# A message-passing layer on one NeuronCore: a variance guard and a residual add change engine, and three call orders are rewritten

## The chip, the cores and the metric

The kernel runs on one core of a Trainium2 chip. The metric is the device time of one execution in microseconds (us). Work is issued on five in-order queues: TensorE (PE in the profile, with its weight loads as PEld), VectorE (DVE), ScalarE (ACT), GpSimd (POOL) and SyncE (SP, which only issues DMAs here). Each queue starts its instructions in the order in which the program lists them, and stands still at an instruction whose semaphores are not there yet.

## The reference, cut to what matters

There are 100,000 nodes of 64 channels and 25,000 edges sorted by destination.

```python
h = jnp.maximum(_layernorm(x, axis=-1), 0.0)
m = h @ weight[0]
msg = concatenate([m[dst] * ew, m[src] * ew, ea], -1) @ W_pre + b_pre
mean    = segment_sum(msg, dst) / deg
mean_sq = segment_sum(msg * msg, dst) / deg
mn, mx  = segment_min(msg, dst), segment_max(msg, dst)
std = jnp.sqrt(jax.nn.relu(mean_sq - mean * mean) + 1e-05)
...
out = concatenate([m, o_id, o_amp, o_att], -1) @ W_post + b_post
gi, gh = out @ W_ih.T + b_ih, h @ W_hh.T + b_hh
r, z = sigmoid(i_r + h_r), sigmoid(i_z + h_z)
n = tanh(i_n + r * h_n)
result = x + (1.0 - z) * n + z * h
```

Two lines matter here: the guarded standard deviation `std`, and the addition of `x` to the result.

## The kernel before, in words

**Two streams of work.** The dense stream computes every node as if it had no edge. The edge stream computes the last edge of each destination in full, and its rows are scattered over the dense result. The kernel makes 25 steps. Step i does block i of the dense stream (4096 nodes, four chunks of 1024; the last block has two chunks), the message half of edge block i (1024 edges, 8 tiles, in two halves), and the GRU half of edge block p = i-1. It also prepares block n = i+1. The steps are written out, and inside each step the order of calls on each engine is written by hand in a function `step` for DVE, ACT, PE, POOL and SP. There is no scheduler.

**The dense chunk c.** `scale_rows` (ACT, 8 small activations XN<-X) normalizes, `rows_in` (PE) transposes into the PSUM tile TIN, `take_h` (ACT) copies it with a Relu to HT, `gates` (PE, 4 gates of two recorded matmuls each) fills GATE, `gate_r`, `gate_z`, `gate_n` (ACT) are the three nonlinearities, and `reset_n`, `input_n`, `keep_old`, `take_new` (DVE) are the arithmetic between them. `rows_out` (PE) transposes the two halves ZH and ZN back into TOUT, and `add_x` (DVE) adds x into OUT.

**The edge block.** POOL's `gather` fetches 16 tiles of rows with indirect DMAs (10 in part 0, 6 in part 1) into one of four slots of XG. `edge_stats`, `centre_edges`, `weighted` (DVE) normalize; `turn_v` (PE) transposes into the PSUM tile EP and `take_v` (ACT) copies that to VTS; `messages` (PE) writes the messages into EP, `messages` (ACT) copies them and their squares to H; `scan` (DVE) makes running sums S and running extremes MX, one half of the block at a time. `means`, `squares_of_means` (ACT, M2), `variances` and `variances_up` (DVE) and `roots` (ACT, Sqrt in place in MST, then the Sqrt for the next block's norms, SD) make the statistics. One step later `post` (PE) multiplies them, `post_scaled` and `post_sum` (DVE) combine them into HO, `turn_ho` (PE) and `take_ho` (ACT) transpose that into HOT, and `edge_gates` (PE), `edge_gates_rz` (ACT, RZ), `edge_reset_n`, `edge_input_n` (DVE) and `edge_gate_n` (ACT, NG) are the GRU, in two halves. `edge_mix_less`, `edge_mix_times`, `edge_mix_plus` (DVE, in DG) mix, and `edge_residual` adds the gathered x and writes RES. SP's `park` copies RES to a spare buffer, and POOL's `scatter` writes its rows with 8 indirect DMAs.

**The single EP tile.** Messages, `post`, `turn_ho`, both halves of `edge_gates` and `turn_v` all use EP, so they follow each other. For instance `post` waits for the scans to have read the messages, `turn_ho(p)` for `post_sum(p)` (semaphore od_done; its other wait is for `keep_h` of a step earlier), `edge_gates(p, 1)` for the first `edge_input_n`, and the next `messages` for both copies of `take_v`.

**ScalarE's tables.** Sqrt needs another function table than Sigmoid and Tanh, so each step has two table loads around `roots`. All ACT instructions are recorded at line 940.

**POOL's step.** `gather(i+2, 0)`, then `scatter(i-2)`, then `gather(i+2, 1)`. The first waits for RES of block i-2, because it reuses that block's slot.

The instructions that the prediction counts, by their names in the profile: T<-GATE,DB,SR is `reset_n`; U<-T,GATE `input_n`; ZH `keep_old`; ZN `take_new`; OUT<-X,TOUT `add_x`; T<-EP,COEFS `post_scaled`; HO<-T,EP `post_sum`; MST<-S,SEG `means`.

Of the kernel before, what the change touches and what calls it, by code (L numbers as in the profile page):

```python
# [29 lines left out]
P = 128  # L30
# [9 lines left out]
TILES = 8  # L40
# [9 lines left out]
EPS = 1e-5  # L50
PARTS = 3
SLOTS = 4
AR = 5
PER_STEP = 14
assert LAST_TILES == TH
assert LAST_START <= STRIDE * (BLOCKS - 1) < NODES and EDGES <= EDGES_PADDED

# [55 lines left out]
def gnn_kernel(nc, x, gidx, keys, key_b, attr_r, by_row, by_channel, biases, b_pre, deg_hist, ident, out):  # L113
# [4 lines left out]
    with ctx:  # L118
# [6 lines left out]
        def sem(name):  # L125
# [141 lines left out]
            vt_done vt_copied qk_done qk_evac sums_scanned scan_done means_ready squares_ready v_ready std_ready  # L267
            o_done od_done t3_done t3_copied g_done sig_g gru_u tanh_g res_done
# [141 lines left out]
        def _(pool):  # L410
# [21 lines left out]
            def gather(b, part):  # L432
# [62 lines left out]
        def _(dve):  # L495
# [17 lines left out]
            def making(name, ins):  # L513
                chained(ins)
                made[name] = done[0]
# [135 lines left out]
            def variances(i):  # L651
                dve.wait_ge(q["squares_ready"], i.times(1, 1))
                e = slice(0, P * tiles_of(i))
                making("v", tt(MST[C:P, e], MST[C:P, e], M2[C:P, e], ALU.subtract))

            def variances_up(i):
                after("v")
                e = slice(0, P * tiles_of(i))
# [36 lines left out]
            def edge_residual(b, tiles=TILES):  # L695
                t = slice(0, tiles)
                if b.j is not None or b.off > 1:
                    dve.wait_ge(scattered[b.par], b.next(-2).pair(16 * TILES))
                    dve.wait_ge(q["parked_rows"], b.times(16, -16))
                after("dg")  # L700
                tt(RES[b.par][:, t, :], DG[:, t, :], XG[b.slot][:, t, 0, :], ALU.add).then_inc(q["res_done"], 1)

            def step(i, new=True, old=True):


                p, n = i.next(-1), i.next()
                done[0] = 0
                reset_n(i, 0)
                input_n(i, 0)
                if old:  # L710
                    add_x(p, 3)
                keep_old(i, 0)
                take_new(i, 0)
                scan(i, 0)
                scan(i, 1)
                keep_h(i)
                reset_n(i, 1)
                if new:
                    edge_stats(n)
                input_n(i, 1)  # L720
                if new:
                    row_stats(n, 0)
                keep_old(i, 1)
                take_new(i, 1)
                if old:
                    post_scaled(p)
                if new:
                    row_stats(n, 1)
                if old:
                    post_sum(p)  # L730
                means(i)
                if new:
                    row_stats(n, 2)
                reset_n(i, 2)
                variances(i)
                input_n(i, 2)
                variances_up(i)
                if old:
                    edge_reset_n(p, 0)
                keep_old(i, 2)  # L740
                if old:
                    edge_input_n(p, 0)
                if new:
                    row_stats(n, 3)
                add_x(i, 0)
                if new:
                    centre_edges(n)
                    rstd(n)
                    shifts(n)
                take_new(i, 2)  # L750
                if new:
                    weights(n)
                if old:
                    edge_reset_n(p, 1)
                    edge_input_n(p, 1)
                add_x(i, 1)
                if new:
                    weighted(n)
                reset_n(i, 3)
                input_n(i, 3)  # L760
                keep_old(i, 3)
                if old:
                    edge_mix_less(p)
                    edge_mix_times(p)
                take_new(i, 3)
                if old:
                    edge_mix_plus(p)
                add_x(i, 2)
                if old:
                    edge_residual(p)  # L770

            b0 = At(None, 0)
            for c in range(CHUNKS):
# [161 lines left out]
            edge_residual(last, LAST_TILES)  # L935

        @block.scalar
        def _(act):
# [102 lines left out]

            def step(i, new=True, old=True):
                p, n = i.next(-1), i.next()
                gate_n(i, 0)
                messages(i, 0)
                take_h(i, 1)
                messages(i, 1)
                scale_rows(i, 2)
                gate_z(i, 1)
                gate_r(i, 1)  # L1050
                take_h(i, 2)
                gate_n(i, 1)
                scale_rows(i, 3)
                gate_r(i, 2)
                if old:
                    take_ho(p)
                squares_of_means(i)
# [4 lines left out]
                gate_n(i, 2)  # L1062
                roots(i, new)
                gate_r(i, 3)
# [5 lines left out]
                if old:  # L1070
                    edge_gate_n(p, 0)
# [5 lines left out]
                if new:  # L1077
                    take_v(n)
                    gate_r(n, 0)
                    scale_rows(n, 1)  # L1080
                    gate_z(n, 0)

            roots(At(None, -1), cur=False)
# [19 lines left out]
        def _(pe):  # L1103
# [115 lines left out]
            def step(i, new=True, old=True):  # L1219
# [2 lines left out]
                rows_in(i, 1)  # L1222
                messages(i, 1)
                gates(i, 1)
                rows_in(i, 2)
                if old:
                    post(p, i)
# [3 lines left out]
                rows_in(i, 3)  # L1231
                if old:
                    edge_gates(p, 0)
                rows_out(i, 0)
                gates(i, 3, (0, 2))
                if old:
                    edge_gates(p, 1)
                rows_out(i, 1)
                gates(i, 3, (3, 1))
                rows_out(i, 2)  # L1240
                if new:
                    rows_in(n, 0)
                    turn_v(n)
                    gates(n, 0, (0, 2))
                    gates(n, 0, (3, 1))
                rows_out(i, 3)

            rows_in(At(None, 0), 0)
# [72 lines left out]
```

## Time and profile before

| | us |
|---|---|
| median of 3 runs | 967.31 (965.35 to 968.4) |
| the profiled execution's own time | 967.29 |
| its span | 965.6 |
| DVE busy | 862.2 (89%) |
| PE busy | 812.4 (84%) |
| ACT busy | 773.8 (80%) |
| POOL busy | 632.3 (65%) |

The span is the time from the first to the last recorded instruction. A share of busy time averages over a setup of about 90 us, 23 even steps and a tail. A step is best read in a stretch in the middle. In the timeline rows of the section below the first column is the start in us, the second the duration, and a bracket at the end tells how long the engine sat idle before and who ended it. An instruction's duration reaches beyond the start of the next one by about 0.1 us, since the engines are pipelined: what it occupies is the distance of the starts.

### The profile page before, as it was taken

The page shows a single profiled execution, that of the slowest core. Times are in us where ns is not written, and L with a number is a line of the kernel's source. Part 1 is how long each engine was busy: PE and PEld are TensorE (multiplying, and loading weights), DVE is VectorE, ACT ScalarE, POOL GpSimd, SP SyncE. Part 2 cuts the span into 40 slices and gives each one's busy share as a digit, 9 for nine tenths or more (in the row PEclk, how much of TensorE's full clock was granted, in tenths as well). Part 3 has the DMA queues.
Part 4 walks back from the last instruction along what each step waited for, and adds up shares of the span by engine and source line. Part 5 has one row for each costly group of instructions (what it writes and reads, how often), then busy time and mean ns, then how long its engine had stood idle before and what let it go on. Part 6 is the DMA issues. An engine that isn't in the chain of part 4 may idle for free. (4 is left out here: it accounts for less than half of the span.)

```text
span 965.6 us, 13488 instructions
## 1 busy us (share of the span) xinstructions
PE 812.4 (84%) x3801; PEld 503.8 (52%) x3801; DVE 862.2 (89%) x1746; ACT 773.8 (80%) x1602; POOL 632.3 (65%) x604
## 2 busy tenths in 40 slices
PE   1177889899999998998999998998999999999871
PEld 0034555555555555655655655655655555555550
DVE  4859799999999999999999999999999999999851
ACT  1178698889889889889889889889888988989930
POOL 5777136777767767776777777776777777762134
PEclk9999899999999999999999999999999999999996
DMA  4343432532542533543444444344354254252211
GB/s 134 76 143 94 157 111 82 185 123 83 188 124 85 188 125 100 174 125 117 158 124 134 142 138 142 121 157 142 103 181 131 88 189 126 86 189 86 98 60 36
DMA packets 45911, 121.74 MB, mean 126 GB/s; under 512 B 14738, under 2 KB 17752, under 8 KB 39694
## 3 DMA queue, kind: packets, MB, share of 16 engines
q1 hardware_dynamic: 27022, 102.82, 30.8%
q0 software_dynamic: 18816, 18.07, 8.2%
q8 instruction: 31, 0.51, 0.2%
q14 instruction: 42, 0.34, 0.1%
HBM read 82.23 MB, written 39.85 MB: 126 GB/s over the span
## 5 line engine op out<-in xcount | busy, mean ns | idle before, releaser
L439 POOL DMA_INDIRECT XG<-in_x,GIDX x392 | 405.1, 1033 | 200.8 <-issue 113.4
L1155 PE MATMUL GATE<-HT,DW 128*128 128x512 f32 x784 | 373.7, 614 | 30.1 <-ACT HT L940 25.7
L444 POOL DMA_INDIRECT out<-RES,FIRST_SIDX x196 | 223.1, 1138 | 114.3 <-issue 59.2
L940 ACT ACTIVATE XN<-X,SHIFT,RSTD 128x64 f32<-128x64 f32 x784 | 270.2, 434 | 0.6
L1155 PEld LDWEIGHTS GATE<-HT,DW 128*128 128x128 f32 x784 | 140.0, 194 | 189.3 <-issue 98.4
L940 ACT ACTIVATE NN<-U,DB 128x512 f32<-128x512 f32 x98 | 70.8, 722 | 80.7 <-DVE U L595 80.7
L1216 PE MATMUL EP<-SW,HOT 128*128 128x256 f32 x392 | 100.6, 379 | 0.0
L545 DVE BATCH_NORM_STATS2 STATS<-X 128x6 f32<-128x128 f32 x392 | 86.0, 286 | 8.9 <-DMA X<-in_x 8.9
L586 DVE SCALAR_TENSOR_TENSOR T<-GATE,DB,SR 128x512 f32<-128x512 f32 x98 | 73.1, 746 | 22.9 <-ACT SR L940 22.9
L1216 PEld LDWEIGHTS EP<-SW,HOT 128*128 128x128 f32 x392 | 74.8, 191 | 13.4
L1164 PEld LDWEIGHTS TOUT<-ID,ZH 128*128 128x128 f32 x392 | 45.1, 141 | 61.9 <-issue 57.1
L1197 PE MATMUL EP<-ROWP,MST 128*128 128x128 f32 x392 | 76.4, 277 | 0.8 <-DVE UG L678 0.8
L1198 PE MATMUL EP<-ROWP,MX 128*128 128x128 f32 x392 | 75.8, 275 | 0.0
L1164 PE MATMUL TOUT<-ID,ZH 128*128 128x128 f32 x392 | 60.1, 276 | 18.5 <-DVE OUT L622 18.5
L1144 PE MATMUL TIN<-ID,XN 128*128 128x128 f32 x392 | 61.9, 281 | 15.6 <-ACT XN L940 15.6
L595 DVE TENSOR_TENSOR U<-T,GATE 128x512 f32<-128x512 f32 x98 | 67.0, 684 | 7.8 <-DVE T L586 0.5
L940 ACT ACT_TABLE_LOAD x54 | 69.3, 1283 | 5.4 <-POOL ONE L420 4.5
L1144 PEld LDWEIGHTS TIN<-ID,XN 128*128 128x128 f32 x392 | 44.6, 141 | 51.1 <-ACT XN L940 28.8
L940 ACT ACTIVATE GATE<-GATE,DB 128x512 f32<-128x512 f32 x98 | 63.5, 647 | 9.7 <-PE GATE L1155 9.1
L611 DVE SCALAR_TENSOR_TENSOR ZN<-GATE,NN 128x512 f32<-128x512 f32 x98 | 67.1, 684 | 1.8 <-ACT NN L940 1.8
L604 DVE TENSOR_TENSOR ZH<-HT,GATE 128x512 f32<-128x512 f32 x98 | 66.5, 679 | 1.4 <-ACT GATE L940 1.3
L940 ACT ACTIVATE SR<-GATE,DB 128x512 f32<-128x512 f32 x98 | 66.8, 681 | 0.3
(169 smaller groups left out, 1329.5 us busy)
## 6 DMA issues: line engine op xcount, KB each, us to landing
SEG<-seg_rows SPq DMA_DIRECT2D x25, 1536.0 KB, 6.8
X<-in_x SPq DMA_DIRECT2D x24, 1024.0 KB, 7.6
out<-OUT SPq DMA_DIRECT2D x24, 1024.0 KB, 5.1
parked<-RES SPq DMA_DIRECT2D x25, 256.0 KB
XG<-in_x,GIDX POOLq DMA_INDIRECT x392
out<-RES,FIRST_SIDX POOLq DMA_INDIRECT x196
ATT<-attr_rows SPq DMA_DIRECT2D x75, 30.0 KB
attr_rows<-X SPq DMA_DIRECT2D x1, 750.0 KB
```

The costliest lines, as they stand in the source:

```text
L439: pool.indirect_dma_start(XG[b.slot][:, t, w, :], None, x, bass.IndirectOffsetOnAxis(GIDX[:, at:at + 1], 0)).then_inc(gathered[b.slot], 16)
L444: pool.indirect_dma_start(out, bass.IndirectOffsetOnAxis(index[:, at + t:at + t + 1], 0), results[:, t, :], None, bounds_check=bound, oob_ ...
L545: last = dve.bn_stats(STATS[:, k, :, :].rearrange("p w k -> p (w k)"), X[b.par][:, 2 * k:2 * k + 2, :].rearrange("p g c -> p c g"))
L586: making("t", stt(T[:, :], GATE[:, 2, :], DB[:, 2:3], SR[c % 2][:, :], ALU.add, ALU.mult))
L611: stt(ZN[c % 2][:, :], GATE[:, 1, :], 1.0, NN[c % 2][:, :], ALU.subtract, ALU.mult, reverse0=True)\
L940: return act.activation(out_, in_, func, **kw)
L1144: last = tr(TIN[:, P * k:P * k + P], XN[i.par][:, g:g + 2, :].rearrange("p g c -> p (g c)"), ID[:, :])
L1155: mm(GATE[:, g, :], DW[:, g, :], HT[c % 2][:, :], start=True, stop=True).then_inc(q["gates_done"], 1)
L1164: last = mm(TOUT[:, P * k:P * k + P], part[c % 2][:, P * k:P * k + P], ID[:, :], is_transpose=True, start=part is ZH and k == 0, stop=part ...
L1197: mm(EPT[:, t, :], MST[:, cols], OW1[:, 0:P], start=True, stop=False)
L1198: last = mm(EPT[:, t, :], MX[b.par][:, cols], OW2[:, 0:P], start=False, stop=True)
L1216: last = mm(EPW[:, t, :], HOT[:, cols], SW[:, :], start=False, stop=t % 2 == 1, skip_group_check=True)
```

## The change

On DVE `variances_up` goes: it raised the difference to at least 0 and added EPS. ACT now does a Relu on the same tile in place, waits for it by the new semaphore v_positive, and takes the Sqrt with EPS as a bias read from a tile. `edge_residual` goes from DVE too: POOL does that add in a new function `finish`, ahead of `gather(i+2, 0)`. It waits for mix_done, a new semaphore that `edge_mix_plus` raises. The calls of `step` are put in another order on DVE, ACT and PE.

```diff
-PER_STEP = 14
+PER_STEP = 12
@@ POOL
+            def finish(b, tiles=TILES):
+                t = slice(0, tiles)
+                pool.wait_ge(q["mix_done"], b.times(1, 1))
+                if b.off > 1:
+                    pool.wait_ge(scattered[b.par], b.next(-2).pair(16 * TILES))
+                    pool.wait_ge(q["parked_rows"], b.times(16, -16))
+                pool.tensor_tensor(RES[b.par][:, t, :], DG[:, t, :], XG[b.slot][:, t, 0, :], ALU.add)\
+                    .then_inc(q["res_done"], 1)
@@ POOL step
+                if ends:
+                    finish(i.next(-2))
                 if more:
                     gather(i.next(2), 0)
@@ POOL end
+            finish(before_last)
             scatter(before_last, final=True)
+            finish(last, LAST_TILES)
             scatter(last, final=True, tiles=LAST_TILES)
@@ DVE
-                making("v", tt(MST[C:P, e], MST[C:P, e], M2[C:P, e], ALU.subtract))
-            def variances_up(i):
-                after("v")
-                ts(MST[C:P, e], MST[C:P, e], 0.0, EPS, ALU.max, ALU.add).then_inc(q["v_ready"], 1)
+                tt(MST[C:P, e], MST[C:P, e], M2[C:P, e], ALU.subtract).then_inc(q["v_ready"], 1)
@@ DVE
             def edge_mix_plus(b, tiles=TILES):
+                wait(dve, q["res_done"], b.times(1))
-                making("dg", tt(DG[:, t, :], DG[:, t, :], NG[:, t, :], ALU.add))
-            def edge_residual(b, tiles=TILES): ...
+                tt(DG[:, t, :], DG[:, t, :], NG[:, t, :], ALU.add).then_inc(q["mix_done"], 1)
@@ ACT roots
-                    act_on(MST[C:P, e], MST[C:P, e], ACT.Sqrt).then_inc(q["std_ready"], 1)
+                    act_on(MST[C:P, e], MST[C:P, e], ACT.Relu).then_inc(q["v_positive"], 1)
+                    act.wait_ge(q["v_positive"], i.times(1, 1))
+                    act_on(MST[C:P, e], MST[C:P, e], ACT.Sqrt, bias=EPSC[C:P, 0:1]).then_inc(q["std_ready"], 1)
```

The new orders, as lists (i, p and n as above):

```
DVE: reset_n 0, add_x(p,3), keep_old 0, input_n 0, scan 0, take_new 0, scan 1, keep_old 1, reset_n 1,
     edge_stats(n), input_n 1, post_scaled(p), means, take_new 1, post_sum(p), keep_h, reset_n 2, input_n 2,
     variances, add_x 0, row_stats(n,0), edge_reset_n(p,0), row_stats(n,1..3), edge_input_n(p,0), keep_old 2,
     rstd(n), shifts(n), take_new 2, weights(n), centre_edges(n), add_x 1, reset_n 3, edge_reset_n(p,1),
     edge_input_n(p,1), input_n 3, keep_old 3, mix_less(p), take_new 3, weighted(n), add_x 2, mix_times(p), mix_plus(p)
ACT: messages 0, take_h 1, gate_n 0, messages 1, scale_rows 2, gate_z 1, gate_r 1, scale_rows 3, take_h 2,
     gate_n 1, gate_r 2, squares_of_means, take_ho(p), gate_n 2, gate_z 2, take_h 3, edge_gates_rz(p,0), roots,
     edge_gate_n(p,0), gate_r 3, edge_gates_rz(p,1), scale_rows(n,0), gate_z 3, take_h(n,0), edge_gate_n(p,1),
     gate_n 3, scale_rows(n,1), gate_r(n,0), take_v(n), gate_z(n,0)
PE:  messages 0, rows_in 1, messages 1, gates 1, rows_out 0, rows_in 2, post(p), gates 2, turn_ho(p), rows_in 3,
     edge_gates(p,0), rows_out 1, gates 3 (0,2), edge_gates(p,1), gates 3 (3,1), rows_in(n,0), rows_out 2,
     gates(n,0), turn_v(n), rows_out 3
```

## Rows read from the trace of the kernel before

**Rows 1.** The page's summary: busy us, share of the span, instructions by engine.
```profile
PE 812.4 (84%) x3801; PEld 503.8 (52%) x3801; DVE 862.2 (89%) x1746; ACT 773.8 (80%) x1602; POOL 632.3 (65%) x604
```
**Rows 2.** DVE's timeline: one period of chunk 3, and the slots of the edited parts.
```profile
483.02 0.75 DVE L586 SCALAR_TENSOR_TENSOR T<-GATE,DB,SR 128x512 f32<-128x512 f32 x1
...
488.22 0.69 DVE L701 TENSOR_TENSOR RES<-DG,XG 128x512 f32<-128x512 f32 x1
488.83 0.75 DVE L586 SCALAR_TENSOR_TENSOR T<-GATE,DB,SR 128x512 f32<-128x512 f32 x1
...
498.05 0.75 DVE L586 SCALAR_TENSOR_TENSOR T<-GATE,DB,SR 128x512 f32<-128x512 f32 x1 [0.39 <-ACT SR L940]
...
507.93 1.22 DVE L654 TENSOR_TENSOR MST<-MST,M 64x1024 f32<-64x1024 f32 x1 [0.43 <-ACT M L940]
...
509.90 0.69 DVE L659 TENSOR_SCALAR MST<-MST 64x1024 f32<-64x1024 f32 x1
510.62 0.42 DVE L673 TENSOR_TENSOR TG<-EP,RZ 128x256 f32<-128x256 f32 x1
...
518.43 0.75 DVE L586 SCALAR_TENSOR_TENSOR T<-GATE,DB,SR 128x512 f32<-128x512 f32 x1
```
**Rows 3.** PE's timeline of the same step.
```profile
489.36 1.02 PE L1186 MATMUL EP<-VTS,QW 128*128 128x512 f32 x2
490.22 0.38 PE L1187 MATMUL EP<-ATT,WAUG 128*128 128x512 bf16 x1
...
500.86 3.60 PE L1155 MATMUL GATE<-HT,DW 128*128 128x512 f32 x8
505.06 1.07 PE L1170 MATMUL EP<-ID,HO 128*128 128x128 f32 x8 [0.60 <-DVE HO L668]
...
507.70 1.03 PE L1216 MATMUL EP<-SW,HOT 128*128 128x256 f32 x4
```
**Rows 4.** PE's timeline up to the first message matmul of the next step.
```profile
519.93 3.77 PE L1155 MATMUL GATE<-HT,DW 128*128 128x512 f32 x8
523.87 0.63 PE L1164 MATMUL TOUT<-ID,ZH 128*128 128x128 f32 x4 [0.16 <-DVE OUT L622]
...
524.77 1.02 PE L1186 MATMUL EP<-VTS,QW 128*128 128x512 f32 x2
```
**Rows 5.** ACT's timeline of the same step.
```profile
490.43 0.72 ACT L940 ACTIVATE NN<-U,DB 128x512 f32<-128x512 f32 x1 [0.33 <-DVE U L595]
491.06 1.18 ACT L940 ACTIVATE H<-EP 64x512 f32<-64x512 f32 x2
...
493.96 2.76 ACT L940 ACTIVATE XN<-X,SHIFT,RSTD 128x64 f32<-128x64 f32 x8
...
497.90 0.60 ACT L940 ACTIVATE HT<-TIN 128x512 f32<-128x512 f32 x1
...
508.95 0.59 ACT L940 ACTIVATE RZ<-EP 128x512 f32<-128x512 f32 x1
...
510.64 1.28 ACT L940 ACT_TABLE_LOAD   x1
...
515.76 2.76 ACT L940 ACTIVATE XN<-X,SHIFT,RSTD 128x64 f32<-128x64 f32 x8
```
**Rows 6.** ACT's groups by form: busy us, mean ns, idle before.
```profile
L940 ACT ACTIVATE M<-MST 64x1024 f32<-64x1024 f32 x24 | 25.4, 1057 | 0.6
...
L940 ACT ACTIVATE NG<-UG 128x256 f32<-128x256 f32 x49 | 20.3, 414 | 1.5 <-DVE UG L678 1.5
```
**Rows 7.** POOL: its wait in this step, and a fill of its own.
```profile
489.18 0.94 POOL L439 DMA_INDIRECT XG<-in_x,GIDX  x1 [2.58 <-DVE RES L701]
...
L416 POOL MEMSET DW<- 128x512 f32 x1 | 0.5, 524 | 0.0
```
**Rows 8.** DVE's timeline of step 1, and POOL's of the tail.
```profile
109.83 0.88 DVE L545 BATCH_NORM_STATS2 STATS<-X 128x6 f32<-128x128 f32 x4 [2.70 <-DMA X<-in_x]
...
941.24 0.97 POOL L444 DMA_INDIRECT out<-RES,FIRST_SIDX  x1 [11.66 <-DVE RES L701]
```

More of the change, by code:

```diff
@@ L266, in gnn_kernel @@
             shift_ready xn_scaled norm_done h_kept parked_rows
-            vt_done vt_copied qk_done qk_evac sums_scanned scan_done means_ready squares_ready v_ready std_ready
-            o_done od_done t3_done t3_copied g_done sig_g gru_u tanh_g res_done
+            vt_done vt_copied qk_done qk_evac sums_scanned scan_done means_ready squares_ready v_ready v_positive std_ready
+            o_done od_done t3_done t3_copied g_done sig_g gru_u tanh_g mix_done res_done
             gathered0 gathered1 gathered2 gathered3 scattered0 scattered1
@@ L653, in variances @@
                 e = slice(0, P * tiles_of(i))
-                making("v", tt(MST[C:P, e], MST[C:P, e], M2[C:P, e], ALU.subtract))
-            def variances_up(i):
-                after("v")
-                e = slice(0, P * tiles_of(i))
-                ts(MST[C:P, e], MST[C:P, e], 0.0, EPS, ALU.max, ALU.add).then_inc(q["v_ready"], 1)
+                tt(MST[C:P, e], MST[C:P, e], M2[C:P, e], ALU.subtract).then_inc(q["v_ready"], 1)
             def post_scaled(b, tiles=TILES):
@@ L691, in edge_mix_plus @@
                 t = slice(0, tiles)
+                wait(dve, q["res_done"], b.times(1))
                 after("dg")
-                making("dg", tt(DG[:, t, :], DG[:, t, :], NG[:, t, :], ALU.add))
[L695 to L701, printed above, removed]
+                tt(DG[:, t, :], DG[:, t, :], NG[:, t, :], ALU.add).then_inc(q["mix_done"], 1)
             def step(i, new=True, old=True):
@@ L708, in step @@
                 reset_n(i, 0)
-                input_n(i, 0)
                 if old:
@@ L712, in step @@
                 keep_old(i, 0)
+                input_n(i, 0)
+                scan(i, 0)
                 take_new(i, 0)
-                scan(i, 0)
                 scan(i, 1)
-                keep_h(i)
+                keep_old(i, 1)
                 reset_n(i, 1)
@@ L720, in step @@
                 input_n(i, 1)
+                if old:
+                    post_scaled(p)
+                means(i)
+                take_new(i, 1)
+                if old:
+                    post_sum(p)
+                keep_h(i)
+                reset_n(i, 2)
+                input_n(i, 2)
+                variances(i)
+                add_x(i, 0)
                 if new:
                     row_stats(n, 0)
-                keep_old(i, 1)
-                take_new(i, 1)
                 if old:
-                    post_scaled(p)
+                    edge_reset_n(p, 0)
                 if new:
                     row_stats(n, 1)
[L729 to L732, printed above, removed]
                     row_stats(n, 2)
[L734 to L740, printed above, removed]
+                    row_stats(n, 3)
                 if old:
                     edge_input_n(p, 0)
+                keep_old(i, 2)
                 if new:
[L744 to L747, printed above, removed]
                     rstd(n)
@@ L752, in step @@
                     weights(n)
+                    centre_edges(n)
+                add_x(i, 1)
+                reset_n(i, 3)
                 if old:
@@ L755, in step @@
                     edge_input_n(p, 1)
[L756 to L759, printed above, removed]
                 input_n(i, 3)
@@ L763, in step @@
                     edge_mix_less(p)
-                    edge_mix_times(p)
                 take_new(i, 3)
-                if old:
-                    edge_mix_plus(p)
+                if new:
+                    weighted(n)
                 add_x(i, 2)
                 if old:
-                    edge_residual(p)
+                    edge_mix_times(p)
+                    edge_mix_plus(p)
             b0 = At(None, 0)
@@ L934, in _ @@
             edge_mix_plus(last, LAST_TILES)
-            edge_residual(last, LAST_TILES)
         @block.scalar
@@ L1043, in step @@
                 p, n = i.next(-1), i.next()
-                gate_n(i, 0)
                 messages(i, 0)
                 take_h(i, 1)
+                gate_n(i, 0)
                 messages(i, 1)
@@ L1050, in step @@
                 gate_r(i, 1)
+                scale_rows(i, 3)
                 take_h(i, 2)
                 gate_n(i, 1)
-                scale_rows(i, 3)
                 gate_r(i, 2)
+                squares_of_means(i)
                 if old:
                     take_ho(p)
-                squares_of_means(i)
+                gate_n(i, 2)
                 gate_z(i, 2)
@@ L1061, in step @@
                     edge_gates_rz(p, 0)
-                gate_n(i, 2)
                 roots(i, new)
+                if old:
+                    edge_gate_n(p, 0)
                 gate_r(i, 3)
@@ L1069, in step @@
                 gate_z(i, 3)
-                if old:
-                    edge_gate_n(p, 0)
                 if new:
@@ L1077, in step @@
                 if new:
+                    scale_rows(n, 1)
+                    gate_r(n, 0)
                     take_v(n)
-                    gate_r(n, 0)
-                    scale_rows(n, 1)
                     gate_z(n, 0)
@@ L1224, in step @@
                 gates(i, 1)
+                rows_out(i, 0)
                 rows_in(i, 2)
@@ L1233, in step @@
                     edge_gates(p, 0)
-                rows_out(i, 0)
+                rows_out(i, 1)
                 gates(i, 3, (0, 2))
@@ L1237, in step @@
                     edge_gates(p, 1)
-                rows_out(i, 1)
                 gates(i, 3, (3, 1))
+                if new:
+                    rows_in(n, 0)
                 rows_out(i, 2)
                 if new:
-                    rows_in(n, 0)
-                    turn_v(n)
                     gates(n, 0, (0, 2))
                     gates(n, 0, (3, 1))
+                    turn_v(n)
                 rows_out(i, 3)
```

## The prediction

> **What bounds the kernel now.** I read the page's summary first [rows 1]: VectorE is busy 89% of the span, the other engines less. A share over the whole span does not say what sets a step, so I went to the timelines of one step in the middle. `reset_n` of chunk 3 starts at 483.02 and at 518.43 [rows 2]: the period is 35.41 us. In it DVE sits idle twice, for 0.39 and 0.43 us [rows 2]. So DVE occupies about 34.6 of 35.41 us, and looks like the bound.
>
> But there is a second line of the same length, which hardly touches DVE. I followed the one EP tile and ScalarE's queue round a step, from the first message matmul to the same matmul one step later, 489.36 to 524.77, again 35.41 us [rows 3, 4]. Four links make it:
>
> 1. 489.36 to the start of `turn_ho` at 505.06: 15.70 us [rows 3]. Its end belongs to DVE, since `turn_ho` waited 0.60 us for `post_sum`.
> 2. `turn_ho`, `take_ho`, `edge_gates(p,0)`, to ScalarE's RZ at 508.95: 3.89 us [rows 3, 5].
> 3. RZ, table load, two Sqrt, table load, `gate_r` 3, RZ, and the eight XN of the next block, to 518.52 (515.76 + 2.76): 9.57 us [rows 5].
> 4. `rows_in`, `turn_v`, four gates, `rows_out` 3: 6.25 us [rows 3 to 5].
>
> The question is what taking work off DVE does to this line, as the edits add ScalarE work to link 3 and the new order changes links 1 and 4.
>
> **DVE's part.** `variances_up` held DVE from 509.90 to 510.62, 0.72 us, and `edge_residual` from 488.22 to 488.83, 0.61 us [rows 2]. Both go from each of the steps with an old block. The new order also puts something between `reset_n` and `input_n` in three chunks instead of two, worth about 0.2 us (an estimate: the second needs the first's result). DVE's demand falls from 34.6 to about 33.1 us a step. If DVE alone set the pace, the kernel would gain 2.3 us a step.
>
> **POOL's part.** POOL waited 2.58 us for RES in its step [rows 7], so its 24 indirect DMAs with their gaps take 35.41 - 2.58 = 32.8 us. The add comes in addition. The trace has no two-input instruction of POOL. The nearest row is a fill of a 128x512 tile, 0.52 us [rows 7]: one such pass is the lower end, three (two reads and a write) the upper, 1.6 us; I take two, 1.05 us. With a gap of 0.3 us POOL's demand is 34.2 us (33.7 to 34.7), still under 35.41. It lies beside DVE's step. Its users come late: the RZ write, which waits for res_done, comes some 19 us into the step, and the gathered rows have about as much room. If the cover went, each us of the add would cost a us per step.
> The Trainium skill (GPSIMD Engine Reference, section Performance versus the Vector engine) speaks against this part: it has a two-input fp32 add of 2048 elements at 4497 ns on GpSimd, about twice VectorE's time. A quarter of it, as an estimate from that page, is 1.12 us against the 0.69 us of the RES row [rows 2]; with it POOL's demand would be 34.3 us, and the time the same.
>
> **ScalarE's part, and the line, link by link.**
>
> Link 1. `messages`, now ahead of `gate_n` 0, no longer waits for it: the message matmuls were done at 490.60 and the copies started at 491.06, 0.46 us gained; `gate_n` then stands between them and XN for 0.66 us [rows 3, 5]. XN of chunk 2 so starts 4.60 - 0.46 + 0.66 = 4.80 us after the message matmul. From there two groups of XN, `gate_z` 1, `gate_r` 1 and `take_h` 2 follow. Before, XN to the end of HT took 498.50 - 493.96 = 4.54 us with one group [rows 5]; another is 2.66 us more, and 0.14 us of the old stretch was a wait for gates that the new order does not have. That gives 7.06 us, so HT of chunk 2 is there at 11.86. Then four gates, 3.60 us less 0.17 of overlap [rows 3], and PE is at `turn_ho` at about 15.40 (0.3 better than 15.70). By DVE's list `post_sum` is done by about 14.9, and the wait of 0.60 us is gone: here ScalarE's order, not DVE, now sets the start. Minus 0.30 us.
>
> Link 2. From `turn_ho` to the end of the gate matmuls is 508.73 - 505.06 = 3.67 us [rows 3]; RZ started 0.2 us late behind other work, and `gate_n` 2 and `take_h` 3 now fit ahead of it. 3.70 us, minus 0.19.
>
> Link 3. RZ to the table load was 1.69 us, with a `gate_n` in it [rows 5]. `gate_n` moves out, the Relu comes in. The nearest row is ScalarE's Square of the same tile half, 1.06 us [rows 6]; nearest bounds are 0.96 (its slot alone) and 1.15. Since Sqrt waits for the Relu's end, the whole counts: 0.50 + 1.06 + 0.05 = 1.61 us. Load to the end of XN stays 7.88 us [rows 5], plus 0.09 us for the bias read from a tile (0 to 0.1, an estimate from ScalarE's other forms), plus `edge_gate_n(p,0)`, moved in front of `gate_r` 3: 0.41 less the overlap, 0.30 us [rows 6]. Sum 9.88 us, plus 0.31. Relu needs no third load: HT is a Relu too and has none ahead of it [rows 5].
> The Trainium skill (ScalarE: Activation LUTs, section Rules for kernel authors) would leave a maximum or an add on VectorE. The rows agree in price: 0.72 us on DVE against 1.06 on ScalarE, and here the dearer one lies on the line that closes the step.
>
> Link 4. `rows_out` 2 moves from before `rows_in(n,0)` to behind it, where it holds PE ahead of the gates: plus 0.90 us [rows 4]. Before, 0.34 us stood between the last gate and `rows_out` 3 (519.93 + 3.77 - 0.17 = 523.53 to 523.87) for `add_x` [rows 4], now done earlier; and the gates ran 3.77 us instead of 3.60, for `take_new`. Of the two I take 0.45 us back. `turn_v` behind the gates changes nothing on PE, and its copies end about when `rows_out` 3 does. 6.70 us, plus 0.45.
>
> Sum: 15.40 + 3.70 + 9.88 + 6.70 = 35.68 us against 35.41, plus 0.27 us a step. The ends of the small terms make it 35.45 to 35.95. The 1.3 to 1.5 us that DVE loses become waits on DVE, at `scan` 0, at `keep_old` 1 and 3, at `edge_reset_n(p,0)` and at `mix_less`.
>
> **Outside the even steps.** In step 1 DVE waited 2.70 us for X at `row_stats(n,0)` [rows 8]; that call comes some 7 us later now: minus 2.7 us. In the tail the Relu (half a tile, 0.6 us) and `edge_gate_n` (0.3 us) stand in ScalarE's way to the last RES but one, and POOL scatters without a break from 941.24 to the end [rows 8], so both adds of POOL count, about 0.4 us more than DVE's for the first and 0.9 us (with its gap) for the second: plus 2.3 us.
>
> Over 23 even steps: 23 x 0.27 = 6.2 us; 6.2 - 2.7 + 2.3 = +5.8 us. The profiled execution took 967.29 us in all, 1.7 beyond its span, and the median is 967.31, so the difference counts from there: **973 us**. The bounds of the line give 968.1 (23 x 0.04) to 979.3 (23 x 0.54).
>
> **Rivals.** 0.3% (2.9 us) is about what a measurement of this kernel tells from no change; per step that is 0.13 us.
>
> *Same.* The line's links cancel: 35.41 to 35.55 us. For it: four links of both signs, each uncertain by 0.1 us. 965 to 970 us.
>
> *Faster.* The line is shorter than I have it, by a step of PE or ScalarE that overlaps where I put one behind the other (rows_out 2 under the wait for HT, the table load under the Relu). From 0.4 us below my sum the kernel gains, down to where POOL holds at 34.2 us: 23 x (35.41 - 34.2) = 28 us, 939 us; halfway 953. For it: DVE had only 0.8 us idle, and that is what was relieved. Against it: the links are sums of rows of queues that run in order.
>
> *Slower by more.* A wait that I count as covered is not: `post` starts behind both `rows_in` 2 and the last scan, and these two are within 0.2 us of each other. If DVE's scans come 0.5 us late, at the first copies of H, each step costs 0.5 us more: 985 us.
>
> **Chances.** The forecast line, 969.9 to 979: 0.42. Same: 0.22. Faster: 0.26. Slower by more: 0.10. Part of the forecast line's lower bound is already in Same. So faster 0.26, same 0.22, slower 0.52. The range for 8 in 10 reaches halfway down the faster rival and over most of the slower one: 952 to 982 us; the likeliest case alone has 969 to 979.
>
> **What the profile after would show.** A period of 35.55 to 35.95 us; DVE busy near 830 us with idle time of 2 to 3 us a step; `turn_ho` started by ScalarE's HT and not by `post_sum`; a Relu of 1.06 us between RZ and the table load, still two loads a step; POOL's add near 1.05 us and POOL's wait for mix_done near 1.4 us. A period under 35.2 us, or a POOL that never waits, makes the forecast wrong.

## The result: 7% slower, and the profile after

The changed kernel takes 1038.51 us (median of 4 runs, 1035.24 to 1042.71) against 967.86 for the kernel before: ratio 1.074, 95% interval 1.069 to 1.078, 71 us more. The prediction had 973 us, with 952 to 982 for its range: slower was right, the size was off by a factor of twelve.

The page of the changed kernel, its summary and its row of the granted clock; they answer to [rows 1].
```profile
span 1033.5 us, 13486 instructions
...
PE 825.0 (80%) x3751; PEld 531.0 (51%) x3801; DVE 840.1 (81%) x1696; ACT 838.4 (81%) x1651; POOL 657.9 (64%) x629
...
PEclk9999999999899999899998999998999899999886
```
DVE fell by 22 us of busy time and ACT rose by 65. The Relu accounts for some 25 of these 65 (24 x 1.05 us). The group of table loads shows what else: 78 of them, 31 us more than in the kernel before, which has 54, two a step. First the row after, then the row before:
```profile
L935 ACT ACT_TABLE_LOAD x78 | 100.1, 1283 | 5.8 <-POOL ONE L420 4.5
```
```profile
L940 ACT ACT_TABLE_LOAD x54 | 69.3, 1283 | 5.4 <-POOL ONE L420 4.5
```
ScalarE's timeline around `roots` in one step shows where the third stands (start us, duration us); it answers to [rows 5].
```profile
496.24 0.60 ACT L935 ACTIVATE RZ<-EP 128x512 f32<-128x512 f32 x1 [0.27 <-PE EP L1213]
496.86 1.05 ACT L935 ACTIVATE MST<-MST 64x1024 f32<-64x1024 f32 x1
497.93 1.28 ACT L935 ACT_TABLE_LOAD   x1
499.22 1.14 ACT L935 ACTIVATE MST<-MST,EPSC 64x1024 f32<-64x1024 f32 x1
500.39 0.36 ACT L935 ACTIVATE SD<-STATS,EPSC 128x48 f32<-128x48 f32 x1
500.77 1.28 ACT L935 ACT_TABLE_LOAD   x1
502.06 0.42 ACT L935 ACTIVATE NG<-UG 128x256 f32<-128x256 f32 x1
502.50 1.28 ACT L935 ACT_TABLE_LOAD   x1
503.79 0.69 ACT L935 ACTIVATE SR<-GATE,DB 128x512 f32<-128x512 f32 x1
504.38 0.59 ACT L935 ACTIVATE RZ<-EP 128x512 f32<-128x512 f32 x1
504.86 2.75 ACT L935 ACTIVATE XN<-X,SHIFT,RSTD 128x64 f32<-128x64 f32 x8
```
The Relu stands where it was expected and brings no load. But the new order puts NG, a Tanh, first behind the two Sqrt. The load placed for it brings a table without Sigmoid, and the next instruction, SR, is a Sigmoid: another load. In the kernel before a Sigmoid (SR) came first behind the load, and the same table served the Tanh (NG) too, with no load in between:
```profile
513.40 1.28 ACT L940 ACT_TABLE_LOAD   x1
514.69 0.69 ACT L940 ACTIVATE SR<-GATE,DB 128x512 f32<-128x512 f32 x1
...
518.98 0.42 ACT L940 ACTIVATE NG<-UG 128x256 f32<-128x256 f32 x1
```

TensorE waits for the XN behind all this. Its timeline in the same step, and then the same transposes and gates some steps earlier:
```profile
507.66 0.66 PE L1141 MATMUL TIN<-ID,XN 128*128 128x128 f32 x4 [3.59 <-ACT XN L935]
...
509.02 3.68 PE L1152 MATMUL GATE<-HT,DW 128*128 128x512 f32 x8
```
```profile
275.41 1.11 PE L1141 MATMUL TIN<-ID,XN 128*128 128x128 f32 x4 [3.59 <-ACT XN L935]
...
278.02 4.93 PE L1152 MATMUL GATE<-HT,DW 128*128 128x512 f32 x8
```
The same work takes 1.11 instead of 0.66 us and 4.93 instead of 3.68. The next two rows sum up each stretch, from the transposes to the next step's first message matmul. They give its start and end and its length, then the busy time (and number of instructions) of PE, PEld, DVE, ACT and POOL, then the granted clock as a share of 2.4 GHz (here 1.00 and 0.71), and last what the DMAs did:
```profile
507.66:514.32 6.66, 6.66 (x37) 4.54 (x37) 5.62 (x8) 6.36 (x16) 1.67 (x3) 1.00 0.05 10
```
```profile
275.41:284.57 9.16, 9.16 (x37) 6.25 (x37) 5.67 (x8) 6.36 (x16) 4.35 (x5) 0.71 0.05 11
```
In the second the clock stood at its lower level, 1.2 GHz, until about 281, after TensorE had waited 3.59 us. It had waited just as long in the first and kept 2.4 GHz. This stretch costs 2.5 us. Taken from message matmul to message matmul, the steps of the changed kernel last 37.42 us where all of it is at full clock (12 of 24; the first two of them take 37.6 and 37.8), and 38.7 to 40.0 us where the clock falls inside, mostly in two steps in a row, a long low stretch and then a shorter one. The mean of the last 22 is 38.4, against 35.4 in the kernel before, in which the clock stays up in all even steps. "Even" here means steady, one step like the next, and not every second one.

The line that the prediction summed can be read off the full-clock step. The message matmul is at 476.89 and at 514.32, and `turn_ho` starts at 492.57:
```profile
476.89 1.12 PE L1183 MATMUL EP<-VTS,QW 128*128 128x512 f32 x2
```
```profile
492.57 1.04 PE L1167 MATMUL EP<-ID,HO 128*128 128x128 f32 x8
...
514.32 1.12 PE L1183 MATMUL EP<-VTS,QW 128*128 128x512 f32 x2
```

| link | before | predicted | measured |
|---|---|---|---|
| 1, messages to turn_ho | 15.70 | 15.40 | 15.68 |
| 2, turn_ho to RZ | 3.89 | 3.70 | 3.67 |
| 3, RZ to the end of XN | 9.57 | 9.88 | 11.37 |
| 4, XN to the next messages | 6.25 | 6.70 | 6.71 |
| sum | 35.41 | 35.68 | 37.43 |

So 1.5 of the 1.75 us that the sum lacks are link 3, and the clock comes on top. `turn_ho` starts without a wait, so it no longer waits for `post_sum`, as forecast.

POOL's add takes 1.27 us where 1.05 was expected, and POOL waits 4.68 us for it: no bound.
```profile
513.80 1.27 POOL L449 TENSOR_TENSOR RES<-DG,XG 128x512 f32<-128x512 f32 x1 [4.68 <-DVE DG L702]
```

### The profile page after: what moved, and what is told of

It reads as the page before. It is cut to its first block and busy times, and to the rows that moved or that the text cites. A ratio compares the mean times of both kernels' runs of the same rounds, so it can differ in the third digit from the quotient of the medians.

```text
span 1033.5 us, 13486 instructions
## 1 busy us (share of the span) xinstructions
PE 825.0 (80%) x3751; PEld 531.0 (51%) x3801; DVE 840.1 (81%) x1696; ACT 838.4 (81%) x1651; POOL 657.9 (64%) x629
## 5 line engine op out<-in xcount | busy, mean ns | idle before, releaser
L454 POOL DMA_INDIRECT out<-RES,FIRST_SIDX x196 | 217.8, 1111 | 72.6 <-issue 58.9
L1152 PEld LDWEIGHTS GATE<-HT,DW 128*128 128x128 f32 x784 | 146.8, 198 | 182.9 <-issue 114.1
L1141 PE MATMUL TIN<-ID,XN 128*128 128x128 f32 x392 | 67.4, 299 | 97.6 <-ACT XN L935 96.3
L449 POOL TENSOR_TENSOR RES<-DG,XG 128x512 f32<-128x512 f32 (+1 forms) x25 | 31.1, 1245 | 165.4 <-DVE DG L702 165.4
L1141 PEld LDWEIGHTS TIN<-ID,XN 128*128 128x128 f32 x392 | 48.3, 151 | 130.5 <-ACT XN L935 105.3
L559 DVE BATCH_NORM_STATS2 STATS<-X 128x6 f32<-128x128 f32 x392 | 81.2, 282 | 6.5 <-DMA X<-in_x 6.5
L636 DVE TENSOR_TENSOR OUT<-X,TOUT 128x512 f32<-128x512 f32 x98 | 67.0, 684 | 19.9 <-PE TOUT L1161 17.9
L935 ACT ACTIVATE H<-EP 64x512 f32<-64x512 f32 x98 | 57.6, 588 | 23.0 <-remote 22.4
L652 DVE TENSOR_TENSOR_SCAN S<-SEG,S,H 128x512 f32<-128x512 f32 x48 | 61.7, 1285 | 12.1 <-ACT H L935 12.1
```

What stands on the lines that cost most here:

```text
L454: pool.indirect_dma_start(out, bass.IndirectOffsetOnAxis(index[:, at + t:at + t + 1], 0), results[:, t, :], None, bounds_check=bound, oob_ ...
L559: last = dve.bn_stats(STATS[:, k, :, :].rearrange("p w k -> p (w k)"), X[b.par][:, 2 * k:2 * k + 2, :].rearrange("p g c -> p c g"))
L636: tt(OUT[:, groups, :].rearrange("p g c -> p (g c)"), X[i.par][:, groups, :].rearrange("p g c -> p (g c)"), TOUT[:, :], ALU.add).then_inc( ...
L935: return act.activation(out_, in_, func, **kw)
L1141: last = tr(TIN[:, P * k:P * k + P], XN[i.par][:, g:g + 2, :].rearrange("p g c -> p (g c)"), ID[:, :])
L1152: mm(GATE[:, g, :], DW[:, g, :], HT[c % 2][:, :], start=True, stop=True).then_inc(q["gates_done"], 1)
```

## The experiments

The theory (A): the third table load is most of what the line lacks, and the longer wait that it gives TensorE brings the clock down. The rival (B): POOL's add and DVE's two-input instructions hold each other up, or the reordering as such costs the time. Times are medians, ratios are against the kernel before on the same chip, with 95% intervals. "Period" is the step at full clock, from message matmul to message matmul.

**1. A one-column Sigmoid ahead of the Tanh.**
```diff
                 roots(i, new)
+                act_on(SPARE[:, :], ONE[:, :], ACT.Sigmoid)
                 if old:
                     edge_gate_n(p, 0)
```


> The changed kernel with one ScalarE instruction more: a Sigmoid of one column into a spare tile, between the two Sqrt and the first edge_gate_n of a step. Nothing else moves. Theory A (the changed order puts a Tanh first behind the Sqrt, which brings a table that has no Sigmoid, so that a third load of 1.28 us stands in ScalarE's queue on the line that closes the step, and makes TensorE wait long enough for its clock to fall now and then): two loads a step (54 in all), a period of about 36.3 us instead of 37.4, no stretch at half clock, and 23 x 1.1 = 25 us plus the some 20 us of the clock less: 990 to 996 us. Rival B (GpSimd's add and VectorE's two-input instructions hold each other up, or the reordering itself costs the 70 us): the table load hides behind other waits and the time stays above 1025 us.

1016.73 us, ratio 1.052 (1.049 to 1.055). 54 loads.
```profile
497.64 1.28 ACT L936 ACT_TABLE_LOAD   x1
498.94 0.20 ACT L936 ACTIVATE SPARE<-ONE 128x1 f32<-128x1 f32 x1
499.05 0.40 ACT L936 ACTIVATE NG<-UG 128x256 f32<-128x256 f32 x1
499.35 0.67 ACT L936 ACTIVATE SR<-GATE,DB 128x512 f32<-128x512 f32 x1
```
One step runs wholly at full clock: 36.11 us, 1.3 us under 37.42, as A has it. But all other even steps last 37.5 to 37.7 us with a mean clock of 0.95. So A's first half holds and its second was too simple: TensorE's wait is now 2.27 us, shorter than 3.59, and the clock falls in nearly every step instead of in every second. Of 45 expected microseconds 22 came.

**2. edge_gate_n(p,0) behind gate_r 3.**
```diff
                 roots(i, new)
-                if old:
-                    edge_gate_n(p, 0)
                 gate_r(i, 3)
+                if old:
+                    edge_gate_n(p, 0)
```


> The changed kernel with one call moved on ScalarE: edge_gate_n(p,0) behind gate_r 3 instead of in front of it, so that a Sigmoid comes first behind the Sqrt. Theory A: two loads a step, period 37.4 - 1.3 = 36.1 us, no clock fall, 985 to 992 us, some 2 to 3% above the kernel before: what the other links of the line cost (the Relu, rows_out 2). The prediction's own sum for this line, 35.7 us, would give 973. Rival B: above 1025 us.

1017.18 us, ratio 1.052 (1.049 to 1.055); 55 loads (the one above 54 stands in the tail, where no `gate_r` 3 comes ahead of the Tanh). Every even step lasts 37.6 us at a mean clock of 0.95. TensorE's timeline has the wait, and right behind it transposes and gates that are slow again (1.03 and 4.47 us against 0.60 and 3.68):
```profile
502.10 0.67 PE L1141 MATMUL TIN<-ID,XN 128*128 128x128 f32 x4 [2.17 <-ACT XN L935]
502.59 1.03 PE L1161 MATMUL TOUT<-ID,ZH 128*128 128x128 f32 x4
503.42 1.06 PE L1161 MATMUL TOUT<-ID,ZN 128*128 128x128 f32 x4
504.27 4.47 PE L1152 MATMUL GATE<-HT,DW 128*128 128x512 f32 x8
```

**3. The kernel before, with that one call moved the wrong way.**
```diff
                 roots(i, new)
+                if old:
+                    edge_gate_n(p, 0)
                 gate_r(i, 3)
...
                 gate_z(i, 3)
-                if old:
-                    edge_gate_n(p, 0)
```


> The kernel before with one call moved on ScalarE: edge_gate_n(p,0) directly behind the two Sqrt. Theory A: 78 table loads instead of 54, and since ScalarE's link sets the pace there too, 23 x 1.3 = 30 us more: 995 to 1000 us, more if TensorE's clock falls. If VectorE's busy time sets the pace of the kernel before, as its share of 89% suggests, the third load is partly hidden: 970 to 985 us.

1016.63 us, ratio 1.052 (1.049 to 1.055), 78 loads. Full-clock steps last mostly 36.9 to 37.1 us, 1.6 us more than before, and about every second step falls to 0.95 or 0.96 of the clock and 37.7 to 38.1 us. One call moved ahead of four others costs 50 us in a kernel that is otherwise unchanged. The load's full 1.3 us and the 0.3 us of the moved Tanh show although DVE is the busiest engine: the line through ScalarE did set the pace of the kernel before.

**4 to 6. The two edits in the old order: both, POOL's add alone, the guard alone.**
```diff
 POOL step:  +finish(i.next(-2))      in front of gather(i.next(2), 0)    (experiments 4 and 5)
 DVE step:   -edge_residual(p)                                            (experiments 4 and 5)
 DVE step:   -variances_up(i)                                             (experiments 4 and 6)
 ACT roots:  +Relu, Sqrt with bias=EPSC                                   (experiments 4 and 6)
```


> Both edits (Relu and root with bias on ScalarE, residual add on GpSimd) in the order of calls of before. The line round the step gets the Relu and the bias, 1.15 us more, and gets back up to 0.6 us where it waited for VectorE (post_sum, add_x): 975 to 992 us. If VectorE's work sets the pace it is faster than before, near 940 us, since VectorE loses 1.3 us a step. Two table loads a step in either case.

> The kernel before with the residual add on GpSimd alone; guard and order as before. The line round the step gets no ScalarE work and loses part of its waits for VectorE (post_sum 0.6 us, add_x 0.3 us), while GpSimd's add costs 1.27 us beside 32.8 us of its DMAs: 0 to 0.6 us a step faster, 953 to 967 us. If the 32 us of the run with both edits come from GpSimd's add, it is near 990 us.

> The kernel before with the guard on ScalarE alone (Relu, Sqrt with bias). If the Relu is what lengthens the line in the run with both edits: a full-clock period of 36.2 to 36.5 us, stretches at half clock as there, 985 to 1000 us. If VectorE's freed 0.7 us outweighs it: 950 to 965 us.

| run | us | ratio | full-clock period |
|---|---|---|---|
| both edits | 998.56 | 1.034 (1.031 to 1.036) | 36.17 |
| POOL's add alone | 957.38 | 0.992 (0.990 to 0.994) | 34.99 |
| guard alone | 999.28 | 1.035 (1.033 to 1.036) | 36.57 |

The guard on ScalarE costs 1.16 us a step at full clock, the Relu and the bias by themselves, although DVE gets 0.7 us back; with the clock's falls it makes 33 us. POOL's add gains 0.42 us a step: rival B's first half is refuted. This one edit alone is the fastest kernel of the study. The two prices add up: 1.16 - 0.42 = 0.74 us against the 0.76 us of both edits together (36.17 - 35.41); the run with both has 0.95 of the clock in 11 of its last 22 steps.

Where the 0.42 us come from can be read at the head of the step. In the kernel before, `edge_residual` ran on DVE right ahead of `reset_n` 0, and `gate_n` 0 waited 0.33 us for `input_n` 0; the copies of the messages to H started 1.70 us after the message matmul [rows 3, 5]. With POOL's add `gate_n` 0 waits for nothing and the copies start after 1.28 us (485.42 - 484.14), while `turn_ho` still waits 0.59 us for `post_sum`:
```profile
484.80 0.74 ACT L944 ACTIVATE NN<-U,DB 128x512 f32<-128x512 f32 x1
485.42 1.20 ACT L944 ACTIVATE H<-EP 64x512 f32<-64x512 f32 x2
```
```profile
484.14 1.02 PE L1190 MATMUL EP<-VTS,QW 128*128 128x512 f32 x2
...
499.44 1.06 PE L1174 MATMUL EP<-ID,HO 128*128 128x128 f32 x8 [0.59 <-DVE HO L682]
```

ScalarE's timeline in the guard's run has the guard's price:
```profile
487.85 1.05 ACT L934 ACTIVATE MST<-MST 64x1024 f32<-64x1024 f32 x1
488.92 1.28 ACT L934 ACT_TABLE_LOAD   x1
490.22 1.15 ACT L934 ACTIVATE MST<-MST,EPSC 64x1024 f32<-64x1024 f32 x1
```
From the Relu's start to the load 1.07 us, and 1.15 instead of 1.06 for the Sqrt.

**7, 8. Work for TensorE in its wait.**
```diff
             def rows_in(i, c):
                 ...
-                pe.wait_ge(q["xn_scaled"], i.times(CHUNKS, c + 1))
                 wait(pe, q["td_copied"], i.times(CHUNKS, c))
+                if c == 0 and i.off > 1:
+                    for k in range(14):            # 8 in the second kernel
+                        mm(TIN[:, 0:P], ID[:, :], ID[:, :], start=True, stop=True)
+                pe.wait_ge(q["xn_scaled"], i.times(CHUNKS, c + 1))
```


> The changed kernel with 14 matmuls of no use (identity by identity into TIN, overwritten by the transposes that follow) in the stretch in which TensorE waits 3.6 us for XN of the next block, so that it has work there. The third table load stays. If the half-clock stretches come from TensorE's idle time there: none is left, every period is 37.4 us, and the time falls by 23 x 0.9 = 20 us to 1015 to 1022 us. If the clock falls for another reason (load of the whole chip, time since the start), the steps at 39.9 us stay and the time is 1038 us or more.

> The changed kernel with edge_gate_n(p,0) behind gate_r 3 (no third load) and 8 such matmuls in the wait of 2.2 us. It was at half clock for part of every step, with a period of 37.6 us. If idle time brings the clock down: full clock in all steps, a period of 36.0 to 36.1 us, 980 to 986 us. What is then left above 967 is the cost of the line itself, 0.6 us a step, against 0.27 in the prediction.

With the third load: 1013.66 us, ratio 1.050 (1.048 to 1.052), every even step 37.43 us at full clock. Without it: 983.68 us, ratio 1.019 (1.016 to 1.021), every even step 36.00 us at full clock. Both are as theory A has them. In the second, TensorE's rows:
```profile
484.68 1.95 PE L1140 MATMUL TIN<-ID 128*128 128x128 f32 x16
487.01 0.66 PE L1144 MATMUL TIN<-ID,XN 128*128 128x128 f32 x4 [0.38 <-ACT XN L935]
```
The fillers do nothing but keep TensorE busy, and 25 and 33 us go (against the changed kernel and against experiment 2). So it is TensorE's idle time in this wait that brought the clock down, not the load of the chip or the time since the start.

At full clock the second kernel has both edits and the new order, without the third load: 36.00 us against 36.17 us for both edits in the old order (experiment 4). So the reordering as such costs nothing at full clock, and rival B's second half is refuted there. Without fillers the new order does cost time, through the clock: 1017.18 us (experiment 2) against 998.56.

**9. rows_out 2 back in front of rows_in(n,0), on top of 2, without fillers.**
```diff
-                if new:
-                    rows_in(n, 0)
                 rows_out(i, 2)
                 if new:
+                    rows_in(n, 0)
```


> The changed kernel with edge_gate_n(p,0) behind gate_r 3, and on TensorE rows_out 2 back in front of rows_in(n,0), as in the kernel before. rows_out 2 then runs in TensorE's wait for XN instead of behind it: the line is shorter by up to 0.9 us less what it covered of the wait for HT (0.8 us, of which turn_v no longer takes its share, since turn_v comes behind the gates): the prediction had 0.45 us for it, but with turn_v behind it may give back nothing. The wait that brings the clock down shrinks from 2.2 to 1.3 us. If that is short enough, full clock, a period of 35.2 to 36.0 us, 965 to 983 us; if not, half-clock stretches stay and it is above 990 us.

1003.35 us, ratio 1.037 (1.035 to 1.039). At full clock the period is 36.00 us, exactly that of experiment 8: there the call's place on TensorE is worth nothing. Its 0.9 us come back as two waits, 1.14 us ahead of the transposes and 0.69 us behind them for HT. The clock is up in 10 steps and down in 14, in runs of about five. The 14 us that it is faster than experiment 2 come with the clock: there it was down in every step (37.6 us), here ten steps are at 36.00.

**10. The guard back on VectorE, with fillers, on top of 8.**
```diff
                 variances(i)
+                variances_up(i)
                 add_x(i, 0)
```


> The changed kernel with edge_gate_n(p,0) behind gate_r 3 and 8 useless matmuls in TensorE's wait, as in the run that had a period of 36.00 us, and with the guard back on VectorE, directly behind variances. If the Relu and the bias stand on the line in this order too, 1.1 us a step go: period 34.9 us, 957 to 960 us. If VectorE's 0.7 us more a step binds here, the period stays at 35.5 us or more.

983.38 us, ratio 1.017 (1.015 to 1.019), period 36.08: no gain. The first expectation is refuted, and VectorE's work as such is not the reason either: it sits idle five times in a step, for 0.4 to 0.6 us each. ScalarE's timeline shows why:
```profile
479.18 1.05 ACT L941 ACTIVATE MST<-MST 64x1024 f32<-64x1024 f32 x1
481.40 0.36 ACT L941 ACTIVATE SD<-STATS,EPSC 128x48 f32<-128x48 f32 x1 [1.17 <-DVE STATS L559]
481.78 1.28 ACT L941 ACT_TABLE_LOAD   x1
```
The Relu and the bias, 1.16 us, are gone, and in their place ScalarE stands 1.17 us for the norms' statistics, which the new order computes late on VectorE; in experiment 8 it did not wait there. A second line of the same length lay behind the first.

**11. GpSimd's add, new order, Sigmoid first, rows_out 2 ahead, guard on VectorE.** The edits of 2, 9 and 10 together, no fillers:
```diff
 ACT:  edge_gate_n(p, 0) behind gate_r(i, 3)
 PE:   rows_out(i, 2) in front of rows_in(n, 0)
 DVE: +variances_up(i) behind variances(i)
 ACT: -Relu, -bias of the Sqrt
```

> What is left of the change when its three costly parts are undone: GpSimd's add and the new order, with edge_gate_n(p,0) behind gate_r 3, rows_out 2 in front of rows_in(n,0), and the guard on VectorE. No useless matmuls. Sum of the parts: 36.00 - 1.1 - 0 to 0.45 us = 34.5 to 34.9 us a step at full clock, 945 to 957 us, faster than the kernel before; GpSimd's own 34.7 us a step (32.8 + 1.3 + gaps) is the floor. If its wait of 1 to 2 us still brings the clock down, 965 us or more.

981.04 us, ratio 1.014 (1.012 to 1.016), period 36.02, full clock in all even steps without fillers (TensorE's waits for XN and HT are 0.74 and 0.69 us there). SD waits here too, 27.0 us in 23 steps. The expected 945 to 957 us were missed: the sum of the parts, 34.5 to 34.9, fell with experiment 10.

**12. The same with the statistics sooner.**
```diff
                 post_sum(p)
-                keep_h(i)
                 reset_n(i, 2)
                 input_n(i, 2)
                 variances(i)
+                row_stats(n, 0)
                 variances_up(i)
                 add_x(i, 0)
-                row_stats(n, 0)
                 edge_reset_n(p, 0)
...
                 edge_input_n(p, 0)
+                keep_h(i)
                 keep_old(i, 2)
                 rstd(n)              # with a wait for keep_h, which reads RSTD
```


> The run before this one (GpSimd's add, new order, Sigmoid first, rows_out 2 ahead, guard on VectorE; 36.02 us a step) with row_stats of the next block sooner on VectorE: keep_h goes behind edge_input_n(p,0), row_stats(n,0) between variances and its guard. In that run ScalarE's Sqrt of the norms waited 1.6 to 1.8 us a step for the last row_stats, which it did not do with the guard on ScalarE. If that wait is what swallowed the 1.1 us that the guard's return to VectorE should have given: it falls to about 1.0 us, the period to 35.3 to 35.5 us, 963 to 970 us. If something else holds the step at 36.0 us, the wait shrinks and the period stays.

968.98 us, ratio 1.003 (1.002 to 1.004), period 35.51 us. SD's wait went from 27.0 to 15.4 us in 23 steps, 0.50 us a step, and the period fell by 0.51. (In most steps the wait was 1.1 us and is 0.6 us now; the 1.6 to 1.8 us of the expectation are those of single steps.)
```profile
ACT SD L942 <- DVE STATS L559: 15.4, 23, 1.9
```
That wait is what swallowed the guard's return: the half of it that is gone came back in full, and 0.6 us a step are left. The run also shows that the new order, with its faults undone, is no better than the old one: 969 us against 957 for the old order with POOL's add.

## Why the prediction was wrong, point by point

**The 71 us.** Experiments 7 and 8 split them, by medians, within an us: 1038.5 to 1013.7 is TensorE's clock, 25 us; 1013.7 to 983.7 is the third table load, 30 us; 983.7 to 966.6 is the rest of the line, 17 us. The prediction had the last term alone, at 6 us. Of the 0.59 us a step in it the experiments give the parts: 1.16 for the guard on ScalarE (6), minus 0.42 for POOL's add (5), minus some 0.17 for the new order (8 against 4).

**What bounds the kernel before: right.** The prediction named a line through ScalarE and TensorE as long as DVE's work. Experiment 3 shows the line (a load on it shows in full) and experiment 5 shows DVE on it too: relieving DVE by 0.61 us gave 0.42. But DVE's place on it was not the one that the prediction named. The wait for `post_sum` stayed at 0.59 us; what went was the wait of `gate_n` 0 at the head of the step.

**Link 3: the step that failed.** "Relu needs no third load" is true of the Relu, and was the wrong question. The change moves `edge_gate_n(p,0)` in front of `gate_r` 3, and the prediction charged its 0.30 us without asking what the first function behind the Sqrt decides. Among its signs it had "still two loads a step". There are three, which is 1.3 us a step and, by experiments 7 and 8, 30 us in all. The rest of link 3 came out: without the third load it is 9.95 us (experiment 8) against 9.88. The kernel before gave the hint only in reverse: its load behind SD is followed by a Sigmoid, and its Tanh instructions need no other.
The Trainium skill (ScalarE: Activation LUTs, section Table sets: the hidden batching unit) lists Tanh both in the set of Exp and in that of Sigmoid, and says to order calls by set. The traces agree with both: with Tanh first there are 78 loads, with a Sigmoid of one column in front of it 54, and no load stands between that Sigmoid and the Tanh.

**The clock: the second step that failed, priced at nothing.** Every duration of PE was taken at the rows of before, where the granted clock is 1.00 in the even steps. TensorE's longer waits were counted as waits and as nothing else. They cost another 25 us, and 33 us in experiment 2.

**Link 1: mis-sized.** 15.68 us against 15.40. H starts 1.38 us after the message matmul, not 1.24 (490.60 - 489.36), and XN of chunk 2 takes 2.79 us to `gate_z` as before, not 2.65: the 0.14 us were not a wait for gates. Its own terms add up to 15.29 (11.86 + 3.60 - 0.17), where it wrote 15.40. Each is a tenth or two, but they make most of the difference between 0.27 and 0.59 us a step. The lower bound of the line has a slip of the same size: 23 x 0.04 us gives 967.8, not 968.1.

**Link 2: right. Link 4: the right number by luck** (3.67 and 6.71 us against 3.70 and 6.70). That moving rows_out 2 costs 0.45 us is not what experiment 9 says: putting it back gives nothing, since it stood in the time for which HT is awaited. By TensorE's rows what link 4 pays for is `turn_v` behind the gates (0.87 us, 512.54 to 513.41), which used to fill that time; that it "changes nothing on PE" was wrong. No run moves `turn_v` alone.

**Outside the even steps.** DVE's wait of 2.70 us for X in step 1 [rows 8] is gone, as forecast. The steps at full clock explain 23 x 0.59 = 14 of the 17 us of experiment 8. The first two steps together last as long as before (74.3 against 74.6 us), though the first has a clock of 0.82. The tail, from the last step's first message matmul to the end, is 57.5 us against 52.3. The prediction had 2.3 us for it. Besides its terms the trace has a third table load there, and edge gates at the lower clock (1.91 instead of 1.03 us); which of these makes how much of the tail was not tested.

**The rivals.** "Slower by more" had the right side and a wrong place: `post` was not late. "Faster" failed at its condition: the line was no shorter than summed. That the guard's price on ScalarE is real while DVE's relief is not is borne out by experiment 6 (plus 1.16 us a step). What the Trainium skill (GPSIMD Engine Reference, section Performance versus the Vector engine) has of a two-input add, that it takes GpSimd about twice VectorE's time, is borne out (1.27 against 0.69 us). The edit gains all the same, since POOL had the room.

**Open.** What exactly tips the clock. TensorE waited 3.59 us in the steps of the changed kernel and the clock fell in half of them; it waited 2.17 us in experiment 2 and fell in all; 1.65 us in experiments 4 and 6, and fell in half and in a third. The runs show that filling the wait keeps the clock up, and not why the longer wait is the milder one.

## What to carry to other kernels

When a call on ScalarE moves, write down the sequence of functions around each table switch: the first function behind a load decides which table comes, and one call moved past another can be worth 1.3 us a step. When a change lengthens an engine's wait, ask what the wait itself costs: here TensorE's idle time was charged twice, once as time and once as clock. And before work leaves the busiest engine, follow the line that closes the step: relieving DVE by 0.7 us while adding 1.1 us to ScalarE made each step 1.16 us longer, while the 0.6 us that went to POOL, off that line, gained 0.42 us.

## What the runs showed of the hardware that was not expected

- A Tanh first behind Sqrt costs two loads of 1.28 us, a Sigmoid first costs one, which serves both; a Sigmoid of one column, 0.20 us, is enough to choose the table.
- TensorE's clock fell to 1.2 GHz behind waits of 1.15 us (experiment 9, more than half of the steps) to 3.59 us. In the kernels whose longest wait in an even step was 0.7 to 1.2 us (before, 5, 7, 8, 10, 11, 12) it stayed at 2.4 GHz in all of these. The two ranges overlap, so the longest wait alone does not tell the two cases apart. The low stretch took four gates from 3.7 to between 3.9 and 5.4 us. Matmuls of no use in the wait kept it at 2.4 GHz and made the kernels 25 and 33 us faster.
- GpSimd's two-input add of a 128x512 fp32 tile took 1.27 us, of 128x256 0.75 us, beside VectorE. VectorE never waited for it, and its own adds beside it took 0.68 to 0.69 us, as before.
